# First statistics ahead of the decay rates, spare products on TensorE in two waits, and a last expert tile turned by TensorE

### Which function is being tuned?

```python
x = x + attn_ref(layernorm(x))     # rmsnorm, in_proj, causal conv, ssd scan, out_proj,
                                   # then h1 + silu(h2 @ gate_w) * (h2 @ up_w) @ down_w
x = x + ffn_ref(layernorm(x))
...
# in attn_ref
dt = jax.nn.softplus(zxbcdt[..., -NHEADS:] + dt_bias)
A = -jnp.exp(A_log)                # the decay rates
...
# in ffn_ref: top 2 of 8 experts for each token
h = jax.lax.ragged_dot(x_rep_sort, w1, group_sizes)
h = jax.nn.silu(h) * jax.lax.ragged_dot(x_rep_sort, w3, group_sizes)
out_sort = jax.lax.ragged_dot(h, w2, group_sizes)
...
out = jnp.einsum('tkd,tk->td', out_rep, topk_w)
```

### Which lines change?

Six edits. VectorE's first statistics (`ln1_stats(0)`) stand ahead of the wait for the exponential of the decay rates, and GpSimd waits for the constants itself. GpSimd masks the first two chunks (`masked_dA`) ahead of scaling `wout`. TensorE runs 5 spare products of the identity with the constants, 128x128 by 128x256, once the constants are there, and 8 in the last pass ahead of the wait for `h2_ready`; nothing reads their results. The last expert tile is turned by 7 transposes on TensorE into two banks, which VectorE (4 blocks) and ScalarE (3 blocks) copy out; VectorE scales the tile before it ahead of its copy. In `add_rows` the wait for the scaled rows stands behind the copy of the index instead of ahead of it.

```diff
@@ -26,6 +26,7 @@
 M = 896
 MB = M // P
 SQ = 32
+WARM_START, WARM_LAST = 5, 8
 HALF = M // 2
 TILES = TOKENS * TOP // P + E - 1
 LIST = TOKENS // P
@@ -258,7 +259,7 @@
         ridx_ready, erow_ready, recg_in, rec0_in, recT_ps, ids_ready = map(sem, ("ridx_ready", "erow_ready", "recg_in", "rec0_in", "recT_ps", "ids_ready"))
         gidx_ready, sidx_ready, xT_ps, xT_taken = map(sem, ("gidx_ready", "sidx_ready", "xT_ps", "xT_taken"))
         xg_in = tuple(map(sem, ("xg0_in", "xg1_in")))
-        a_ps, a_taken, b_ps, b_taken, hT_turned, yd_ps, yd_taken, y_added = map(sem, ("a_ps", "a_taken", "b_ps", "b_taken", "hT_turned", "yd_ps", "yd_taken", "y_added"))
+        a_ps, a_taken, b_ps, b_taken, hT_turned, yd_ps, yd_taken, y_added, eT_ps, eT0_taken, eT1_taken = map(sem, ("a_ps", "a_taken", "b_ps", "b_taken", "hT_turned", "yd_ps", "yd_taken", "y_added", "eT_ps", "eT0_taken", "eT1_taken"))
         ln1_step, dt_step, conv_step, gm_step, s_step, a_step, ln2_step, route_step, half_step, table_step = map(sem, ("ln1_step", "dt_step", "conv_step", "gm_step", "s_step", "a_step", "ln2_step", "route_step", "half_step", "table_step"))
         pool_ln1, pool_ry, pool_rh = map(sem, ("pool_ln1", "pool_ry", "pool_rh"))
 
@@ -566,7 +567,14 @@
                               start=(j == 0), stop=(j == JB - 1))
                 last.then_inc(down_ps, 1)
 
+            def keep_warm(bk, times):
+
+
+                for _ in range(times):
+                    mm(bank(bk)[:, 0:D], ident, cst[:, 0:D], start=True, stop=True)
+
             pe.wait_ge(small_in, 32)
+            keep_warm(7, WARM_START)
             hT_(0)
             pe.wait_ge(win_in, 16)
             dt_(0)
@@ -623,6 +631,11 @@
                     z_(b + 1, 2)
                     z_(b + 1, 3)
 
+                if not nxt:
+                    pe.wait_ge(bg_taken, nth(b, CH, CH - 1))
+                    pe.wait_ge(xs_taken, nth(b, CH, CH - 1))
+                    pe.wait_ge(lg_taken, b)
+                    keep_warm(3, WARM_LAST)
                 pe.wait_ge(h2_ready, nth(b, 1, 0))
                 pe.wait_ge(y_taken, nth(b, CH, CH - 1))
                 for k in range(KD):
@@ -690,7 +703,11 @@
                 last.then_inc(done, 1)
 
             def down(i, half, e, first=False):
-                pe.wait_ge(hT_turned, i + 1)
+                if isinstance(i, int) and i == TILES - 1:
+                    pe.wait_ge(eT0_taken, 1)
+                    pe.wait_ge(eT1_taken, 1)
+                else:
+                    pe.wait_ge(hT_turned, i + 1)
                 if not first:
                     pe.wait_ge(yd_taken, i)
                 for j in range(MB):
@@ -727,7 +744,12 @@
                 for half in range(2):
                     tile(pair, half, True, True)
             tile(TILES // 2, 0, True, False)
-            down(TILES - 1, 0, expert_of(TILES - 1))
+            e_last = expert_of(TILES - 1)
+            pe.wait_ge(b_taken, TILES)
+            for j in range(MB):
+                last = transposed(bank(4, 2)[:, j * P:(j + 1) * P], ha[:, j, :])
+            last.then_inc(eT_ps, 1)
+            down(TILES - 1, 0, e_last)
 
 
         @block.scalar
@@ -922,6 +944,8 @@
             with act.Fori(1, TILES - 1) as i:
                 tile(i, True, True)
             tile(TILES - 1, True, False)
+            act.wait_ge(eT_ps, 1)
+            A(hTs[:, 0, 4 * P:], bank(5)[:, 0:(MB - 4) * P], ACT.Copy).then_inc(eT1_taken, 1)
 
 
         @block.vector
@@ -1159,10 +1183,10 @@
             V.memset(hid[0:P - REST, JB - 1, :], 0.0).then_inc(pad_zero, 1)
             V.memset(wdown[0:P - REST, JB - 1, :], 0.0).then_inc(pad_zero, 1)
             v.wait_ge(run_zero, 1)
+            ln1_stats(0)
             v.wait_ge(aneg_exp, 1)
             V.tensor_scalar(aneg, aneg, -1.0, None, ALU.mult).then_inc(aneg_ready, 1)
             v.wait_ge(aneg_ready, 1)
-            ln1_stats(0)
             ln1_h(0)
             hT1(0)
             dt_abs_(0)
@@ -1308,6 +1332,11 @@
                     v.wait_ge(hT_turned, i)
                 V.tensor_tensor(ha.rearrange("p a b -> p (a b)").rearrange("p (a b) -> p a b", a=2), sa,
                                 bank(2, 2).rearrange("p (a b) -> p a b", a=2)[:, :, 0:HALF], ALU.mult).then_inc(b_taken, 1)
+                if isinstance(i, int) and i == TILES - 1:
+                    weigh(i - 1)
+                    v.wait_ge(eT_ps, 1)
+                    V.tensor_copy(hTs[:, 0, 0:4 * P], bank(4)).then_inc(eT0_taken, 1)
+                    return
                 turned(i, half)
                 if prev:
                     weigh(i - 1, second)
@@ -1397,16 +1426,17 @@
                         G.indirect_dma_start(lists, bass.IndirectOffsetOnAxis(ap=slots[:, t, k:k + 1], axis=0),
                                              recs[:, t, k, :], None).then_inc(rec_out, 16)
 
+            g.wait_ge(small_in, 32)
             ln1_scale(0)
             rms_scale(0)
+
+            masked_dA(0, 0)
+            masked_dA(0, 1)
 
             g.wait_ge(wout_in, 16)
             for k in range(4):
                 last = G.tensor_tensor(wout[:, k, :], wout[:, k, :], vec[:, V_MN + k:V_MN + k + 1].to_broadcast([P, D]), ALU.mult)
             last.then_inc(wout_scaled, 1)
-            masked_dA(0, 0)
-            masked_dA(0, 1)
-
             scaled_x(0, 0)
 
             def body(b, prev, nxt):
@@ -1463,12 +1493,12 @@
 
             def add_rows(i, first=False):
 
-                g.wait_ge(yd_taken, i + 1)
                 if not first:
                     g.wait_ge(y_added, 16 * i)
                     pass_wait(5)
                 G.tensor_copy(sidx, ids[:, bass.ds(i, 1)]).then_inc(sidx_ready, 1)
                 g.wait_ge(sidx_ready, i + 1)
+                g.wait_ge(yd_taken, i + 1)
                 pass_wait(6)
                 G.indirect_dma_start(out, bass.IndirectOffsetOnAxis(ap=sidx, axis=0), ys, None,
                                      compute_op=ALU.add, bounds_check=TOKENS + P - 1, oob_is_err=True).then_inc(y_added, 16)
```

### What does the profiler show before the change?

The page is one execution under the profiler, slowest core; times in us unless marked ns, Lnnn a source line. Parts: engine busy times, 40 slices in busy tenths (PEclk is TensorE's granted clock), DMA queues, the critical chain, the costliest instruction groups (busy, mean ns, idle before and its releaser), DMA issues.

```text
span 823.5 us, 10260 instructions
## 1 busy us (share of the span) xinstructions
PE 729.5 (89%) x2718; PEld 463.9 (56%) x2719; DVE 586.4 (71%) x1385; ACT 227.1 (28%) x481; POOL 307.6 (37%) x505
## 2 busy tenths in 40 slices
PE   2987999889998999969807999999999999999972
PEld 1455547664566547644603666666666666666642
DVE  3777845878477865843543888888888888888880
ACT  1473434635444534631102111111111111111110
POOL 2147202732447215631342343344333443344322
PEclk9999999999999999978858999999999999999995
DMA  9700000000010000038726221111211121111111
GB/s 315 289 2 1 0 1 26 27 1 0 2 51 0 0 0 26 27 112 290 110 80 236 77 32 32 26 25 29 35 25 25 25 32 32 25 25 30 27 13 13
DMA packets 30166, 43.72 MB, mean 53 GB/s; under 512 B 4099, under 2 KB 23875, under 8 KB 30128
## 3 DMA queue, kind: packets, MB, share of 16 engines
q1 hardware_dynamic: 21600, 33.15, 12.6%
q0 software_dynamic: 8544, 10.30, 7.7%
HBM read 33.84 MB, written 9.75 MB: 53 GB/s over the span
## 4 chain that ended last, share of the span: by engine, by line
PE 66%; DVE 10%; issue 9%; POOL 9%; DMA 2%; ACT 2%; DVEq 0%; SPq 0%; POOLq 0%; ACTq 0%
PE ps L688 28%; PE ps L697 14%; PE ps L390 5%; PE ps L401 3%; PE ps L357 3%; PE ps L546 3%; PE ps L551 3%; POOL lists L1397 2%; POOL big L1375 2%; DVE big L1294 2%; PE ps L475 1%; PE ps L565 1%; PE ps L373 1%; DVE big L1002 1%; POOL big L1370 1%
## 5 line engine op out<-in xcount | busy, mean ns | idle before, releaser
L1294 DVE STREAM_TRANSPOSE big<-big 32x224 f32<-32x224 f32 x624 | 251.2, 403 | 9.3
L688 PE MATMUL ps<-big 128*128 x624 | 242.7, 542 | 1.1 <-ACT big L910 1.1
L688 PEld LDWEIGHTS ps<-big 128*128 128x128 f32 x624 | 119.1, 191 | 106.0 <-issue 104.1
L1332 POOL TENSOR_TENSOR big<-big 128x1 f32<-128x1 f32 x179 | 56.6, 316 | 279.8 <-DVE big L1302 180.8
L697 PE MATMUL ps<-big 128*128 x546 | 126.9, 385 | 6.3 <-DVE big L1302 5.6
L697 PEld LDWEIGHTS ps<-big 128*128 128x128 f32 x546 | 102.5, 193 | 20.1 <-issue 7.3
L357 PE MATMUL ps<-big 128*128 128x128 f32 (+1 forms) x320 | 53.4, 290 | 57.8 <-DMA big<-lists,big 15.6
L916 ACT ACTIVATE big<-ps 128x896 f32<-128x896 f32 x39 | 35.8, 917 | 217.1 <-PE ps L688 217.1
L357 PEld LDWEIGHTS ps<-big 128*128 128x128 f32 (+1 forms) x320 | 40.7, 150 | 86.6 <-issue 43.6
L1309 DVE TENSOR_TENSOR big<-big,ps 128x896 f32<-128x896 f32 x39 | 42.4, 1088 | 47.5 <-PE ps L688 47.3
L1473 POOL DMA_INDIRECT out_rows<-big x39 | 63.3, 1623 | 23.5 <-issue 23.5
(11 more groups left out here) (169 smaller groups left out, 933.8 us busy)
## 6 DMA issues: line engine op xcount, KB each, us to landing
big<-in_w SPq DMA_DIRECT2D x24, 896.0 KB, 8.6
out_rows<-big SPq DMA_DIRECT2D x4, 512.0 KB, 2.9
xn_rows<-big SPq DMA_DIRECT2D x4, 512.0 KB, 4.1
big<-in_hidden SPq DMA_DIRECT2D x1, 1536.0 KB, 13.9
big<-in_in_proj SPq DMA_DIRECT2D x1, 1288.0 KB, 8.7
big<-in_gate SPq DMA_DIRECT2D x1, 640.0 KB, 13.2
big<-in_up SPq DMA_DIRECT2D x1, 640.0 KB, 7.1
big<-in_down SPq DMA_DIRECT2D x1, 640.0 KB, 7.4
```

What stands on the lines that cost most here:

```text
L688: last = mm(bank(bk + n)[:, 0:HALF], xT[:, k, :], expert_cols(e, off + k * M + n * HALF, HALF), start=(k == 0), stop=(k == KD - 1))
L1294: last = V.transpose(hTs[c * SQ:(c + 1) * SQ, half, :].rearrange("p (j t) -> p j t", j=MB)[:, :, q * SQ:(q + 1) * SQ], ha[q * SQ:(q + 1) * ...
L1332: G.tensor_tensor(idle[:, k:k + 1], half[:, 0:1], half[:, 0:1], ALU.add)
```

### What were the times without the change?

| What | Value |
|---|---|
| Median of three runs (range) | 827.72 us (825.9 to 828.43) |
| Profiled execution: its own time, span | 825.34 us, 823.5 us |
| PE busy, DVE busy, POOL busy | 729.5 us (89%), 586.4 us (71%), 307.6 us (37%) |
| Mean granted TensorE clock | 0.956 |
| Granted clock 362 to 365, 365 to 366, 366 to 375 us | 1.00, 0.56, 0.50 |
| Granted clock 796 to 802, 802 to 803, 803 to 805 us | 1.00, 0.52, 0.50 |

### What did the forecast say?

TensorE was taken to bound most of the span, the change acting where it does not. Start 5.3, last pass 3.9 and tail 5.4 sum to 14.6 us, less about 1 us: 814 us, range 809.5 to 819.

### Faster or slower?

The kernel now needs 1.6% less time.

The changed kernel takes 813.52 us in the median of four runs (808.96 to 815.76), against 826.89 us (825.9 to 828.43). The ratio is 0.9839 with a 95% interval of 0.9814 to 0.9865: 13.3 us faster, between 11.2 and 15.4. A second set of five runs gave 812.38 us and the ratio 0.9838. The profiled execution is the shortest of the first four, 808.96 us, so its differences are larger than those of the medians; its span is 807.1 us against 823.5.

A forecast was written before the change was run, and what follows sets the result against it.

The forecast's parts named there:

- the start: Opening wait: statistics begin at about 4.2 us instead of 7.04 and spare products raise the clock; 5.3 us, or 2.6 without the clock.
- the last pass: Wait ahead of the last pass's MLP: eight spare products fill 3.98 us idle; transposes save 1.1, first products about 2.8: 3.9 us.
- the tail: Last expert tile: TensorE transposes, full-clock products and the index copied ahead send the last row addition out 5.4 us earlier.
- 6.8 us of spare products: Last pass, part of the strongest way to slower: eight products begin at half clock and delay the MLP by 2.9 us.
- the last landing: Tail: the last scaling waits until the row addition before it has landed, 3.8 us from its issue, near 804.6 us.
- the earlier statistics: Start: statistics begin when the input lands, so GpSimd starts about 2.6 us earlier and the chain follows.
- The clock at the start: Start: if the clock has risen when the transposes come, they save 1 us and the sixteen small products 1.7 us.
- the risk: Taken off the sum of gains: about 1 us for a clock that may rise late.

### Why was the prediction right in its sum, and where its steps missed?

The prediction said 814 us out of three gains: 5.3 us at the start, 3.9 in the last pass and 5.4 in the tail, less 1 us. Measured: 813.52 us, and 812.38 in a second set of runs. The main cause is three stretches of the chain where TensorE stood idle or at half clock: the start, the last pass and the tail, cut by 4.0 to 6.7, 3.7 and 5.3 to 5.8 us. By run: without all spare products the kernel took 819.75 us, 6.1 us more than with them, and with the last tile turned by VectorE again 820.05 us, 5.7 us more (both differences from the ratios to the kernel before, run beside each). No run undid the statistics alone; their share rests on the traces.

*The last pass: right.* It was said that eight spare products of 3.4 us fit an idle wait of 3.98 us, keep the clock at full speed, and save 3.9 us. From the out-projection to the down products the stretch took 31.41 us before and 27.68 after, 3.73 us less, and 27.68 again in a second execution. The transposes took 1.09 us for 1.97. The spare products took 3.62 us and left 0.53 of the wait. Left out alone, they cost 4.5 us. In the execution with the tail put back, TensorE came to them at half clock. There the prediction feared 6.8 us of spare products and an MLP delayed by 2.9 us; they took 4.28 us, the transposes behind them ran at full clock (1.09 us), and the 1.06 us that the stretch was longer (28.74) are the out-projection itself, 3.06 us for 1.99.

*The tail: right.* It was said that the last scaling would wait for the landing of the row addition before it, and that 5.4 us would be gained. The products end at 792.65 us and the scaling starts at 793.65, released by the transfer; the tail is 5.26 us shorter, and 5.5 to 5.8 in five further executions with the new tail. By the rows, 3.5 us come from the way between the last tile's product and its down products (3.97 us for 7.45), 2.4 from products that kept full clock (3.28 for 5.70) and 0.3 from the index copied ahead; the landing takes 1.0 back. The prediction saw the last landing; the one before it bounds the tail as well, since VectorE scales the tile before ahead of its copy and that scaling was held by a landing until 788.13 us.

*The start: the step that missed, by a term left at nothing and one that holds only at times.* It was said that the earlier statistics bring 2.6 us and the clock 2.7 more. The statistics brought 4.0: in two traces without the five spare products the chain reaches the first products on the masked rates 4.01 and 3.96 us ahead. Of that 2.6 to 2.7 is the earlier start, as said, and 1.2 came from what the prediction did not see in the profile. VectorE's four normalising instructions and GpSimd's scaling of `wout` had run side by side. The timeline of the kernel before:

```profile
12.68 2.47 POOL L1405 TENSOR_TENSOR big<-big 128x256 f32<-128x256 f32 x4
12.70 2.60 DVE L962 TENSOR_SCALAR big<-big 128x256 f32<-128x256 f32 x4 [3.63 <-POOL big L1358]
```

The durations of all sixteen such instructions, before and after (ns, least, median, most):

```profile
L962 DVE TENSOR_SCALAR big<-big x16: 407/410/742, 12.7 to 262.0; 128x256 f32<-128x256 f32 x8, 128x256 f32 x8
```

```profile
L986 DVE TENSOR_SCALAR big<-big x16: 405/408/414, 10.0 to 254.1; 128x256 f32<-128x256 f32 x8, 128x256 f32 x8
```

Started 2.7 us earlier, VectorE is through before `wout` lands, and the four take 1.38 us for 2.60. That the neighbour slowed them fits every trace but is not shown: no run put the two side by side again, since with the scaling put back ahead of the masks GpSimd first waited 1.67 us for its transfer. In that run VectorE's next instruction, which reads PSUM, did stand beside the scaling and kept its 0.75 us. The Trainium skill ("SBUF — State Buffer", section "SBUF: two separate sides") says that VectorE in some modes and GpSimd take a shared pair of ports in turn. The slower rows agree in kind, though no row shows the mode; exclusion over whole rows would be longer than what is shown, since rows of 1.38 and 2.32 us alone went by together in about 2.6.

*The clock at the start: a condition that holds only at times.* The prediction added 2.7 us if the clock has risen when the transposes come, and took off 1 us for the risk. Of the five executions with these products, transposes and small products ran at full clock in three (1.09 and 1.92 us), the transposes only in one (1.09 and 3.55), and neither in the one with the tail put back (1.97 and 3.55). The gain at the start was thus 6.6 to 6.7, 5.0 or 4.0 us. Left out alone, the five products cost 2.5 us in the medians, with overlapping intervals.

*What the rest gave back, and luck in the sum.* The prediction put the mixer passes before the last, routing and the experts at nothing. Against the one trace of the kernel before they gave 0.7 us in the profiled execution and took 1.3 in a second one; without all spare products they took 4.0. The marks of the profiled execution, the shortest of the first four, add to 16.4 us, those of the second execution to 13.0, and the medians to 13.3. In the passes the clock fell for some microseconds at other places in each trace: near 47, 160 and 262 us in the first, near 75, 165 and 267 in the second, and near 87, 178 and 353 in the kernel before. In routing and experts the loss without spare products (2.3 us) is two rows that no edit touches: the routing lists landed in 7.68 us for 6.54, and the first 16 products of the first expert tile took 9.05 us for 7.89. In the two executions of the changed kernel the same rows took 7.00 and 7.88 us, and 6.66 and 8.08, so the change does not force the longer values. The kernel before has one trace, of an execution of 825.34 us, 1.5 us below its median; how much of the rest is chance and how much a price of the change stays open. That the sum came within 1 us is thus in part luck: the start, counted at 4.3 us with the risk taken off, brought 5.0 and 6.7 in the two executions of the changed kernel, and the parts counted at nothing took some of it back.

### What carries over to other kernels?

Look for places where the engine that bounds the kernel idles a few microseconds ahead of dense work, and price them by the same instructions at both clock levels in the trace; spare products that fit the wait are then worth that difference, and surest where the engine comes to them at full clock (here the 3.7 us of the last pass, against 0, 1.0 or 2.7 us at the start). In the tail nothing overlaps any more, so work that was rightly hidden on a slower engine belongs on the fast one there; the chain then ends at the next wait, here the landing of a transfer, and by that chain a still faster turning would gain nothing. Moving a wait on one engine also moves who runs beside whom, so look in the rows for one instruction with two durations.

### What did the runs show of the hardware?

The clock rises and falls at places that differ between executions of one program: the sixteen small products at 13.5 us took 1.92 us in one execution and 3.55 in the next. The Trainium skill ("TensorE: Matmul & The Clock Gate", section "What's actually happening") says that the point at which the clock rises varies from run to run; these traces agree, since behind the same five spare products the transposes took 1.09 us in four executions and 1.97 in one. At the very start the column of the granted clock reads 1.00 although durations show half speed: with the tail put back it is 1.00 from 11 to 18 us while transposes take 1.97 us for the 1.09 of full speed. There durations decide.

The last scattered row additions landed 3.5 to 4.0 us after their issue, of which the instruction itself is 1.58 us. Two in a row through one buffer therefore set a floor under the tail: from the last issue but one to the last it was 5.52 us (789.51 to 795.03) with the index copied ahead, and 5.0 to 5.3 us in five further executions.
